# Second layer's edge loop divided between VectorE and ScalarE, with a ring of 32 tiles for the gathered rows

## The diff under test

The gathered rows get a ring of 8 groups (32 tiles): three in the old place and five in `hn`, the buffer of the normalised node values; one semaphore counts the groups used. Of the 4 matrices `hotL` of a group ScalarE makes 2 (even groups) or 3 (odd groups), each with two activations over 640 columns (absolute difference, then ReLU of one minus it); VectorE makes the others. VectorE makes `featL` of a group only after the values and matrices of the next group. The eviction of `in2f` goes from VectorE to ScalarE. VectorE's and ScalarE's loops are written out instead of looped.

```diff
--- before.py
+++ after.py
@@ -89,6 +89,11 @@
     return range(NB4 * max(point - 1, 0) // 19, NB4 * point // 19)
 
 
+def act_hots(g):
+
+    return range(2 - g % 2, 4)
+
+
 class Plan:
 
 
@@ -123,7 +128,7 @@
 
 
 PRE = [("par", 1, "act"), ("ln1T", K4, "act"), ("qkv", 3 * NC, "dve")]
-LATER = [("att", NT // 4, "dve"), ("hid", 7, "act"), ("h1T", K4, "dve"), ("in2f", NC, "dve"), ("filt", NT // 4, "dve"),
+LATER = [("att", NT // 4, "dve"), ("hid", 7, "act"), ("h1T", K4, "dve"), ("in2f", NC, "act"), ("filt", NT // 4, "dve"),
          ("f2T", 2, "act"), ("o1", 4, "act"), ("o2", NC, "dve"),
          ("wi", K4, "act"), ("h2T", K4, "act"), ("h0", NC, "act"), ("hT", K4, "act"),
          ("deg", 1, "dve"), ("meanT", NC, "act")]
@@ -409,7 +414,9 @@
         filt = aux[:, :].rearrange("p (t n) -> p t n", n=P)
         uS = bT[:, 0:NC * P].rearrange("p (m n) -> p m n", n=P)
         u_d = nc.dram_tensor("u_d", (NP, P), F32).ap()
-        ringu = fT[:, 0:12 * P].rearrange("p (s n) -> p s n", n=P)
+        UGROUPS = 8
+        hnf = hn[:, :, :].rearrange("p m n -> p (m n)")
+        ringu = [w.rearrange("p (s n) -> p s n", n=P) for w in [fT[:, 512 * j:512 * (j + 1)] for j in range(3)] + [hnf[:, 512 * j:512 * (j + 1)] for j in range(5)]]
         feat = work[:, 5120:5120 + 12 * NF].rearrange("p (s n) -> p s n", n=NF)
         featH = work_r[:, 9088:9088 + 12 * NF].rearrange("p (s n) -> p s n", n=NF)
         featL = wA_r[:, 0:12 * NF].rearrange("p (s n) -> p s n", n=NF)
@@ -481,12 +488,13 @@
         s_abs = sem("s_abs")
         s_ssp = sem("s_ssp")
         s_u_out = sem("s_u_out")
-        s_u_used = [sem(f"s_u_used{k}") for k in range(3)]
+        s_u_used = sem("s_u_used")
         s_feat = sem("s_feat")
         s_feat_full = sem("s_feat_full")
         s_featH = sem("s_featH")
         s_feat_used = [sem(f"s_feat_used{k}") for k in range(3)]
         s_agg1 = sem("s_agg1")
+        s_hot_act = sem("s_hot_act")
         s_hs = [sem(f"s_hs{k}") for k in range(2)]
         s_hs_used = [sem(f"s_hs_used{k}") for k in range(2)]
         s_counts = sem("s_counts")
@@ -607,7 +615,7 @@
             sp.dma_start(b_f2, a["L1_gnn_b2"].rearrange("(o n) -> o n", o=1).to_broadcast([P, 192])).then_inc(s_l1w, 16)
 
             store_counted(1)
-            sp.wait_ge(s_by_dve, plan.by[:plan.number("in2f", NC - 1)].count("dve"))
+            sp.wait_ge(s_by_act, plan.by[:plan.number("in2f", NC - 1)].count("act"))
             sp.dma_start(u_d.rearrange("(m p) n -> p m n", p=P), uS).then_inc(s_u_out, 16)
 
             for l in range(2):
@@ -741,10 +749,11 @@
 
             pool.wait_ge(s_u_out, 16)
             for t in range(NT):
-                if t >= 12:
-                    pool.wait_ge(s_u_used[t // 4 % 3], t // 12)
-                pool.indirect_dma_start(out=ringu[:, t % 12, :], out_offset=None, in_=u_d,
-                                        in_offset=bass.IndirectOffsetOnAxis(ap=dstx[:, t:t + 1], axis=0)).then_inc(s_row_in[t % 12], 16)
+                g = t // 4
+                if g >= UGROUPS and t % 4 == 0:
+                    pool.wait_ge(s_u_used, g - UGROUPS + 1)
+                pool.indirect_dma_start(out=ringu[g % UGROUPS][:, t % 4, :], out_offset=None, in_=u_d,
+                                        in_offset=bass.IndirectOffsetOnAxis(ap=dstx[:, t:t + 1], axis=0)).then_inc(s_row_in[g % UGROUPS], 16)
 
             pool.wait_ge(s_norm, 6)
             pool.wait_ge(s_l3par, 8 * 16)
@@ -899,11 +908,20 @@
             step(last)
             for part in ZPARTS:
                 act.activation(tf[:, part], tf[:, part], ACT.Ln, scale=0.5, bias=half[:, :]).then_inc(s_z, 1)
-
-            with act.Fori(0, NB4 // 3) as i:
-                for k in range(3):
-                    act.wait_ge(s_feat_full, i * 3 + (k + 1))
-                    act.activation(featH[:, 4 * k:4 * k + 4, :], feat[:, 4 * k:4 * k + 4, :], ACT.Copy).then_inc(s_featH, 1)
+            for m in range(NC):
+                take("in2f", m, uS[:, m, :], P, scale=float(B1) ** -0.5)
+
+            for g in range(NB4):
+                k = g % 3
+                act.wait_ge(s_feat_used[k], g // 3 + 1)
+                for j in act_hots(g):
+                    last = act.activation(hotL[k][:, j, :], iota[:, :], ACT.Abs, bias=srcf[:, 4 * g + j:4 * g + j + 1], scale=-1.0)
+                step(last)
+                for j in act_hots(g):
+                    last = act.activation(hotL[k][:, j, :], hotL[k][:, j, :], ACT.Relu, bias=ones[:, 0:1], scale=-1.0)
+                last.then_inc(s_hot_act, 1)
+                act.wait_ge(s_feat_full, g + 1)
+                act.activation(featH[:, 4 * k:4 * k + 4, :], feat[:, 4 * k:4 * k + 4, :], ACT.Copy).then_inc(s_featH, 1)
             act.wait_ge(s_agg, 2)
             act.activation(agg1, ps[:, 0:NC * 512].rearrange("p (m n) -> p m n", n=512)[:, :, 0:NF], ACT.Copy).then_inc(s_agg1, 1)
             take_turned("f2T", hT, 2)
@@ -1332,9 +1350,6 @@
             for k in range(K4):
                 dve.wait_ge(s_job, plan.number("h1T", k))
                 dve.tensor_copy(hT[:, k, :], plan.slot(ps, "h1T", k)[:, 0:NP]).then_inc(s_by_dve, 1)
-            for m in range(NC):
-                dve.wait_ge(s_job, plan.number("in2f", m))
-                dve.tensor_scalar(uS[:, m, :], plan.slot(ps, "in2f", m)[:, 0:P], float(B1) ** -0.5, None, ALU.mult).then_inc(s_by_dve, 1)
             for n, part in enumerate(ZPARTS):
                 dve.wait_ge(s_z, n + 1)
                 dve.scalar_tensor_tensor(zf[:, part], zf[:, part], 0.0, tf[:, part], ALU.max, ALU.add).then_inc(s_ssp, 1)
@@ -1344,37 +1359,39 @@
                                   b_fc.unsqueeze(1).to_broadcast([P, 4, P]), ALU.add).then_inc(s_by_dve, 1)
             dve.wait_ge(s_by_dve, plan.by[:plan.number("filt", NB4 - 1)].count("dve"))
 
-            with dve.Fori(0, NB4 // 3) as i:
-                step.enter(i, 6)
-                for k in range(3):
-                    for j in range(4):
-                        dve.wait_ge(s_row_in[4 * k + j], i * 16 + 16 * (2 * TURNS + 1))
-
-                    dve.wait_ge(s_feat_used[k], i + 1)
-                    u = ringu[:, 4 * k:4 * k + 4, :]
-                    s = u[:, :, 0:F1]
-                    v = u[:, :, F1:P].rearrange("p s (c f) -> p s c f", c=3)
-                    w = filt[:, bass.ds(i * 12 + 4 * k, 4), :]
-                    y = attr[:, bass.ds(i * 12 + 4 * k, 4), 20:24]
-                    ys = y[:, :, 0:1].to_broadcast([P, 4, F1])
-                    yv = y[:, :, 1:4].unsqueeze(3).to_broadcast([P, 4, 3, F1])
-                    f = feat[:, 4 * k:4 * k + 4, :]
-                    fv = f[:, :, 2 * F1:NF].rearrange("p s (c w f) -> p s c w f", c=3, w=2)
-                    dve.tensor_tensor(t1, w[:, :, 0:F1], ys, ALU.mult)
-                    dve.tensor_tensor(t2, w[:, :, 2 * F1:3 * F1], s, ALU.mult)
-                    dve.tensor_tensor(t3, w[:, :, 3 * F1:4 * F1], ys, ALU.mult)
-                    step(dve.tensor_tensor(t4, v, yv, ALU.mult))
-                    dve.tensor_tensor(f[:, :, 0:F1], t1, s, ALU.mult)
-                    dve.tensor_tensor(fv[:, :, :, 0, :], t2.unsqueeze(2).to_broadcast([P, 4, 3, F1]), yv, ALU.mult)
-                    dve.tensor_tensor(fv[:, :, :, 1, :], t3.unsqueeze(2).to_broadcast([P, 4, 3, F1]), v, ALU.mult).then_inc(s_u_used[k], 1)
-                    step(dve.tensor_reduce(t5, t4.rearrange("p s c f -> p s f c"), AX.X, ALU.add))
-                    dve.tensor_tensor(f[:, :, F1:2 * F1], t5, w[:, :, F1:2 * F1], ALU.mult).then_inc(s_feat_full, 1)
-                    for j in range(4):
-                        dve.tensor_scalar(hotL[k][:, j, :], iota[:, :], srcf[:, bass.ds(i * 12 + (4 * k + j), 1)], None, ALU.is_equal)
-
-                    dve.wait_ge(s_featH, i * 3 + (k + 1))
-                    dve.tensor_tensor(featL[:, 4 * k:4 * k + 4, :], f, featH[:, 4 * k:4 * k + 4, :], ALU.subtract).then_inc(s_feat, 1)
-            step.leave(NB4 // 3)
+            def lower_of_feat(g):
+                k = g % 3
+                dve.wait_ge(s_featH, g + 1)
+                dve.tensor_tensor(featL[:, 4 * k:4 * k + 4, :], feat[:, 4 * k:4 * k + 4, :], featH[:, 4 * k:4 * k + 4, :], ALU.subtract).then_inc(s_feat, 1)
+
+            for g in range(NB4):
+                k, tiles = g % 3, slice(4 * g, 4 * g + 4)
+                dve.wait_ge(s_row_in[g % UGROUPS], 16 * (2 * TURNS) + 64 * (g // UGROUPS + 1))
+
+                dve.wait_ge(s_feat_used[k], g // 3 + 1)
+                u = ringu[g % UGROUPS]
+                s = u[:, :, 0:F1]
+                v = u[:, :, F1:P].rearrange("p s (c f) -> p s c f", c=3)
+                w = filt[:, tiles, :]
+                y = attr[:, tiles, 20:24]
+                ys = y[:, :, 0:1].to_broadcast([P, 4, F1])
+                yv = y[:, :, 1:4].unsqueeze(3).to_broadcast([P, 4, 3, F1])
+                f = feat[:, 4 * k:4 * k + 4, :]
+                fv = f[:, :, 2 * F1:NF].rearrange("p s (c w f) -> p s c w f", c=3, w=2)
```

(15 more changed lines are left out.)

## What the kernel has to compute

```python
xs = x[:, :B]                                    # B = 128
xv = x[:, B:].reshape(n, B, 3)
hs = xs @ w_in2f_s / math.sqrt(B)                # F = 32 columns
hv = jnp.einsum('nbc,bf->nfc', xv, w_in2f_v) / math.sqrt(B)
s = hs[idx_j]
v = hv[idx_j]
ys = Yr_ij[:, 0]
yv = Yr_ij[:, 1:4]
t_s1 = s * ys[:, None]
t_s2 = jnp.einsum('efc,ec->ef', v, yv) * IS3
t_v1 = s[:, :, None] * yv[:, None, :]
t_v2 = v * ys[:, None, None]
...
h = ssp(f_ij @ W1 + b1)
Wij = (h @ W2 + b2) * rcut_ij[:, None]
Wf = Wij.reshape(-1, F, 6)
edge = jnp.concatenate([(t_s1 * Wf[..., 0])[..., None], (t_s2 * Wf[..., 1])[..., None], t_v1 * Wf[..., 2:3], t_v2 * Wf[..., 3:4], ...
agg = jax.ops.segment_sum(edge.reshape(edge.shape[0], -1), idx_i, num_segments=n).reshape(n, F, 16)
s_in = jnp.concatenate([agg[..., 0], agg[..., 1]], axis=1)
v_in = jnp.concatenate([agg[..., 2:5], agg[..., 5:8]], axis=1)
```

## Where the time went without the edit

| | |
|---|---|
| device time, median of 3 runs (lowest to highest) | 1533.26 us (1529.74 to 1534.57) |
| profiled execution: time / span in the trace | 1529.58 us / 1527.8 us |
| busy over the span: PE / PEld | 1253.6 us (82%) / 822.5 us (54%) |
| busy: DVE / ACT / POOL | 939.9 us (62%) / 322.3 us (21%) / 417.6 us (27%) |
| mean granted TensorE clock | 0.914 of full speed |

### Its profile

How to read it: one execution, slowest core, us unless ns; L and a number is a source line. 1 busy time by engine, 2 the same in 40 slices (tenths; PEclk the granted TensorE clock), 3 DMA queues, 4 the chain that set the end, 5 groups by cost and what they waited for, 6 DMA issues and landing times.

```text
span 1527.8 us, 16190 instructions
## 1 busy us (share of the span) xinstructions
PE 1253.6 (82%) x5528; PEld 822.5 (54%) x5547; DVE 939.9 (62%) x1471; ACT 322.3 (21%) x465; POOL 417.6 (27%) x365
## 2 busy tenths in 40 slices
PE   3699447748978859999997777589999997999995
PEld 3454234434544447744456777445857665556564
DVE  7552457683444454324569996539989899699120
ACT  2202111112100232100221111423041232411410
POOL 5778665533666030000025772000000001000000
PEclk8799778879989969999979999799999998899898
DMA  6337376664865001110121111225675658465000
GB/s 217 90 74 238 121 225 212 209 213 125 281 172 164 0 4 53 43 69 1 43 44 33 40 41 42 84 109 166 207 246 173 233 187 276 169 198 187 0 0 34
DMA packets 79501, 191.92 MB, mean 126 GB/s; under 512 B 13198, under 2 KB 16235, under 8 KB 75988
## 3 DMA queue, kind: packets, MB, share of 16 engines
q1 hardware_dynamic: 57588, 119.48, 24.1%
q0 software_dynamic: 18928, 52.64, 12.4%
q10 hardware_dynamic: 2928, 19.01, 3.2%
HBM read 168.98 MB, written 22.03 MB: 125 GB/s over the span
## 4 chain that ended last, share of the span: by engine, by line
PE 53%; DVE 15%; issue 10%; ACT 5%; POOL 5%; another core or an unknown queue 5%; DMA 3%; DVEq 1%; SPq 1%; ACTq 0%
PE ps L1588 15%; PE ps L1892 5%; POOL etab_d L697 5%; PE ps L1768 4%; PE ps L1758 4%; PE ps L1699 3%; PE ps L1932 3%; PE ps L1557 3%; DVE aux L1420 3%; PE ps L1922 2%; PE ps L1737 2%; PE ps L1655 1%; PE ps L1811 1%; DMA xs<-in_x 1%
## 5 line engine op out<-in xcount | busy, mean ns | idle before, releaser
L1420 DVE SCALAR_TENSOR_TENSOR aux<-att,attb,aux 128x1024 f32<-128x1024 f32 x152 | 186.1, 1281 | 2.4 <-DMA att<-in_L_gnn_basis 2.3
L746 POOL DMA_INDIRECT fT<-u_d,dstx x84 | 101.1, 1204 | 159.2 <-DMA u_d<-bT 120.3
L1588 PE MATMUL ps<-wA,hn 128*128 128x512 f32 (+1 forms) x480 | 132.4, 438 | 6.0 <-issue 6.0
L1290 DVE TENSOR_SCALAR work<-iota,srcf,flag 128x640 bf16<-128x640 f16 x168 | 63.2, 442 | 88.8 <-PE ps L1738 88.7
L1699 PE MATMUL ps<-work,hT 128*128 128x512 f32 x168 | 97.6, 673 | 17.4 <-DVE work L1244 11.5
L697 POOL DMA_INDIRECT etab_d<-aux,edge x80 | 97.5, 1219 | 45.3 <-issue 43.0
L1588 PEld LDWEIGHTS ps<-wA,hn 128*128 128x128 f32 x480 | 73.4, 193 | 64.9 <-issue 64.7
L751 POOL TENSOR_TENSOR xs<-xs,rows 128x2560 f32<-128x2560 f32 x1 | 6.5, 6495 | 365.1 <-ACT hn L764 365.1
L1420 DVE SCALAR_TENSOR_TENSOR aux<-wA,attb,aux 128x1024 f32<-128x1024 f32 x80 | 104.4, 1347 | 0.0
L1588 PE MATMUL ps<-aux,wA 128*128 128x512 f32 (+1 forms) x320 | 91.3, 449 | 7.0 <-issue 3.5
L1825 PE MATMUL ps<-work_r 128*128 128x256 f32 x280 | 70.5, 292 | 21.2 <-DVE wA_r L1376 21.2
(11 more groups left out here) (380 smaller groups left out, 2659.7 us busy)
## 6 DMA issues: line engine op xcount, KB each, us to landing
att<-in_L_gnn_basis SPq DMA_DIRECT2D x80, 512.0 KB, 3.9
wA<-in_L_gnn_basis SPq DMA_DIRECT2D x40, 512.0 KB, 3.7
work<-early_d ACTq DMA_DIRECT2D x9, 1024.0 KB, 9.0
wA<-in_L_gnn_W_self SPq DMA_DIRECT2D x6, 1024.0 KB
early_d<-work SPq DMA_DIRECT2D x4, 1024.0 KB
wA<-in_L_gnn_W SPq DMA_DIRECT2D x4, 1024.0 KB
wA<-in_L_gnn_W SPq DMA_DIRECT2D x8, 512.0 KB, 3.6
adj_d<-work SPq DMA_DIRECT2D x2, 1600.0 KB, 5.3
```

The costliest lines, as they stand in the source:

```text
L746: pool.indirect_dma_start(out=ringu[:, t % 12, :], out_offset=None, in_=u_d, in_offset=bass.IndirectOffsetOnAxis(ap=dstx[:, t:t + 1], axis ...
L1290: last = dve.tensor_scalar(hotS[:, 4 * k + j, :], iota16[:, :], srcf[:, at], flag[:, r, at], ALU.is_equal, ALU.mult)
L1420: ins = dve.scalar_tensor_tensor(acc[:, r, part], bas[u], factor, acc[:, r, part], ALU.mult, ALU.add)
L1588: last = pe.matmul(o[:, at:to], lhsT, rhs[:, at:to], start=n == 0, stop=n == len(pairs) - 1)
```

## Timing with the edit

The kernel now needs 0.94% more time.

The change made the kernel slower: 1545.87 us (median of 10 runs, 1540.51 to 1553.21) against 1531.08 us before (10 runs, 1526.65 to 1535.11). The ratio is 1.0094, with a 95% interval of 1.0073 to 1.0116, which is 14 us. The profiled execution took 1552.03 us, its span is 1550.3 us.

What follows compares the result with a forecast made beforehand. VectorE was taken to bound the edge loop, then TensorE at 5.3 us a group. The loop would end near 923 us by gathers or 927 by TensorE, the 21 us coming through whole: 1512 us, range 1502 to 1522.

Steps and rivals of the forecast that it cites:

- VectorE bounded the loop: Edge loop before the change: VectorE busy 126.2 of 134 us, TensorE 106.7, ScalarE 21.3; 6.4 us a group.
- 2.5 of the 4 matrices could leave it: Edge loop: on average 2.5 matrices of 0.53 us a group go off VectorE, 1.3 us.
- VectorE's need after that: Edge loop: VectorE would need 5.0 us a group once the matrices are moved off it.
- TensorE as the next bound: Edge loop: TensorE's 40 matmuls, 5.1 us, plus hand-offs should pace each group at 5.3 us.
- a deeper ring makes no gather cheaper: Edge loop: the deeper ring lets gathers run ahead but leaves each at 1.25 us and about 0.3 us of issue.
- The step that failed: Edge loop: gathers were counted as GpSimd's time only, four needing 6.2 us, and running ahead was given no cost elsewhere.
- the loop's end: Edge loop: end near 923 us by gathers ending about 910 plus 12 us, or 927 us by TensorE's pace.
- the 910 to 917 that were forecast: End of the loop's 84 gathers from 787 us: 917 at 1.55 us each, about 910 with shorter ones ahead.
- The way to a slower time that was named: Edge loop: denser traffic stretches gathers to 1.9 us with issue, loop ends at 959, time 1544 us; chance of slower 0.03.
- the way to the loop's first matmul: Start of the edge loop: put at 816 us, the later first featL giving back the filter matmuls' 2 us.
- 1.55 in the forecast: Edge loop: time for each of 84 gathers, from 1.25 us and about 0.3 us of issue.

## Afterwards

### Why the prediction was wrong

The main cause of the slower time is the ring of 32 tiles. It lets GpSimd's gathers run on without a pause, 1.25 us apart, into the first groups of the loop, and beside them TensorE stands still, in time in which it waits for nothing that the profile shows, and VectorE and ScalarE with it. With the ring cut to 12 tiles and the work divided as changed, the ratio to the kernel before was 0.9984 (0.9943 to 1.0026) instead of 1.0094 (1.0073 to 1.0116); with the ring of 32 kept and a fill of 0.22 us ahead of each gather, which GpSimd waits for, it was 0.9913 (0.9881 to 0.9946); with nothing gathered at all, 0.9871 (0.9797 to 0.9944). Point by point:

- That VectorE bounded the loop and that 2.5 of the 4 matrices could leave it was right. VectorE's need after that was put at 5.0 us a group; its 126.2 us over 21 groups, less 1.3 us a group, would have given 4.7, and with nothing gathered it was busy 4.6. This changes nothing in the sum, which TensorE's pace sets. TensorE as the next bound at 5.3 us a group was right as well: with nothing gathered the loop's matmuls took 111.3 us, 5.3 us for each of 21 groups, where the kernel before took 134 us.
- That a deeper ring makes no gather cheaper holds for an undisturbed one: the median stayed at 0.94 to 0.95 us. The mean over the loop's gathers fell from 1.25 to 1.06 us, as fewer of them met VectorE's work.
- The step that failed is that gathers cost only GpSimd's time, so that running ahead is free for the others. The forecast put the loop's end near 923 to 927 us, set by GpSimd's last gather plus 12 us or by TensorE's pace; in the profile the last matmul starts at 968.3 us. The last gather ended at 918.6 us, near the 910 to 917 that were forecast, but 50 us and not 12 were left to do behind it. Of the 41 to 45 us, some 20 lie in one stall: TensorE started 9 matmuls between 829 and 850 us, where at 5.3 us a group 160 would have run. Some 7 are the late start of the loop's matmuls, 823 instead of 816 us, and some 12 the stretch after 850 us, 118 us for 801 matmuls that 5.3 us a group would do in 106. There VectorE stood still for 2.6, 5.4 and 2.8 us from 868, 892 and 908 us on, the last time behind 6.9 us in which TensorE's granted clock was 0.51.
- The way to a slower time that was named, gathers stretched to 1.9 us each, did not happen. Its time of 1544 us lies near the measured one by accident.
- A term that was too small is the way to the loop's first matmul, which was put at 816 us. The first gather came at 788.4 us (786.9 before), the first values of the loop at 812.0 us (808.1 before), and from these to the first matmul it took 11.1 us (6.6 before), as featL of the first group now waits for the second group's values and matrices. In the kernel with fills that way took 9.1 us.

Why a stall lasts is in part argued. With VectorE at work a gather that meets its subtraction takes longer. In the stall one gather started at 835.61 us, 0.07 us after VectorE's subtraction of 1.20 us, and took 1.96 us; the six that followed, with VectorE idle, took 0.94 or 0.95 us each. So a VectorE that stands still keeps the gathers close, until the ring is full: GpSimd stopped at 845.1 us, and TensorE's last wait of over 1 us in the stall ended at 849.0 us. With the ring of 32 tiles and all matrices on VectorE GpSimd stopped at 832.3 us, and that wait ended at 836.1 us, 4 us later in both. A ring of 32 tiles is full later than one of 12. With the work divided the ratio was 0.9984 with 12 tiles, 1.0014 with 20 (the intervals of these two overlap) and 1.0094 with 32; with all matrices on VectorE it was 0.9998 with 12 and 1.0205 (1.0106 to 1.0304) with 32.

The Trainium skill, page "SBUF — State Buffer", section "SBUF: two separate sides", says that GpSimd cannot write the descriptors of a DMA that it issues while VectorE holds the port pair that the two share, in some of VectorE's operations; the gather of 1.96 us against 0.94 us agrees that VectorE's work holds gathers up, though which of its operations hold the pair no run here separates. The same section says that TensorE and ScalarE never wait on such a port, which would leave TensorE's 1.40 us an instruction to some other cause; the traces here do not contradict that.

Why the gain did not come with the short ring either: with 12 tiles and the divided work three stalls of 5 us were left in its profile, and the ratio stayed at 0.9984 (0.9943 to 1.0026). That VectorE's smaller share of the work makes them, as it stretches fewer gathers, is argued and not shown. In the kernel before, VectorE's work stretched one gather of four to 1.99 us and the gathers came 1.63 us apart on average in the loop (1.55 in the forecast); its trace has no such stall there. A stretch of it (GpSimd's timeline: start, duration, idle before it):

```profile
862.69 0.94 POOL L746 DMA_INDIRECT fT<-u_d,dstx  x1 [0.59 <-DVE work L1369]
863.94 1.11 POOL L746 DMA_INDIRECT fT<-u_d,dstx  x1 [0.31 <-issue]
865.35 1.99 POOL L746 DMA_INDIRECT fT<-u_d,dstx  x1 [0.30 <-issue]
867.65 0.95 POOL L746 DMA_INDIRECT fT<-u_d,dstx  x1 [0.30 <-issue]
869.18 0.94 POOL L746 DMA_INDIRECT fT<-u_d,dstx  x1 [0.59 <-DVE work L1369]
```

What stays open is what the gathers and the other engines' instructions share. The bandwidth of the DMA engines is an unlikely answer: they were busy 0.13 of the time at 41 GB/s in the stall, and 0.13 at 36 GB/s in the loop with fills, which had none. Nor does the trace show code being loaded in the stall: its two instruction queues moved no packet between 795 and 856 us. The Trainium skill, page "Runtime: NRT & Kernel Launch", section "Instruction fetch mechanics", says that an engine's code comes in blocks of 16 KiB over a DMA queue of its own; the packets of one of the two queues, at 790.6 and 856.4 us, agree in size. The section names the cost of branches in this fetch as one reason why kernels prefer unrolled loops; here the written-out loops of VectorE and ScalarE made no difference, 0.9998 (0.9973 to 1.0022) with the ring of 12 and all matrices on VectorE. The fill also makes GpSimd wait for its own semaphore ahead of each gather; whether it is the greater distance or that wait that helps was not tried.

### What to carry to other kernels

A deeper ring takes away a producer's pauses, and the other engines may need them: before deepening one, look at what the others do in the stretches in which the producer runs without a pause. When every engine but GpSimd stands still and the profile names "issue" or "remote", look at the gathers beside it, and try a short operation ahead of each, or a shorter ring, before giving up the change. A change of two parts is best timed in its two halves: here the division with the short ring was worth nothing measurable, the deep ring without the division cost 2% (1.1 to 3.0%), and with a fill between gathers both together gained 0.9%.

### What the runs showed of the hardware

- Beside gathers of 128 rows of 512 bytes, issued 1.25 us apart, TensorE came down to one instruction each 1.40 us for some 20 us, with DMA engines busy 0.13 of the time. With nothing gathered it never waited over 0.7 us in the loop, and with a fill ahead of each gather, 1.44 us apart or more, not over 1.6 us.
- Not every close gather does this: the 12 gathers ahead of the loop in the kernel before also came 1.25 us apart, and the filter matmuls beside them ran on without a wait over 1.1 us.
- TensorE's granted clock was 0.54 from 829 to 850 us, near the lower of its two levels (1.2 of 2.4 GHz); it started 9 matmuls in those 21 us. In the 118 us after it was 0.95. Its matmuls came 0.21 us apart after the stall until 854.4 us, and 0.12 us apart from then on.
